# Sixteen-row edge loads, a half-precision inverse permutation, and a shorter last half group

## The diff under test

Each edge array is loaded as 112, 15 and 1 rows by three transfers in place of 127 and 1 by two. In the inverse permutation the slot and tile one-hots are 16-bit floats; as a 16-bit float holds whole numbers only up to 2048 exactly, the node number is shifted to -1600..-1 and 1..1600, both choices share it, and each choice has an accumulator of its own, so that some VectorE steps behind the products are added or changed. In the last group of the last stage the second half's two hidden layers are computed on 245 columns; that group is written out after the loop of TensorE, which runs over the other four.

```diff
--- before.py
+++ after.py
@@ -282,10 +282,14 @@
         hot_count = wk(10280, NX * NT)
         inv_i = [wk(10480 + a * 2 * NT, 2 * NT).bitcast(I32).rearrange("p (k t) -> p k t", k=2) for a in range(2)]
         inv_slot, inv_tile = [wk(10480 + a * 2 * NT, 2 * NT).rearrange("p (k t) -> p k t", k=2) for a in (2, 3)]
-        inv_id = wk(10480 + 8 * NT, 2 * NT).rearrange("p (k t) -> p k t", k=2)
+        inv_id = wk(10480 + 8 * NT, NT)
+        inv_late = wk(10480 + 9 * NT, NT)
         inv_v, inv_w, inv_empty, inv_own = [wk(10480 + 10 * NT + a * TE, TE) for a in range(4)]
-        inv_toh = wk(5120, 2 * NT * TE).rearrange("p (c t) -> p c t", t=TE)
-        inv_soh = [wk(8192 + a * P, P) for a in range(4)]
+        MID = NT * P // 2
+        assert MID <= 2048
+        inv_bank = [bank[7][:, k * 64:k * 64 + TE] for k in range(2)]
+        inv_toh = wk(5120, NT * TE).bitcast(F16).rearrange("p (c t) -> p c t", t=TE)
+        inv_soh = [wk(8192 + a * P, P // 2).bitcast(F16) for a in range(4)]
         xt = [wk(4096 + b * D, D) for b in range(XR)]
         xT = [wk(6912 + b * D, D) for b in range(2)]
         hp = [wk(7424 + b * H0, H0) for b in range(2)]
@@ -442,8 +446,11 @@
             full = (NT - 1) * P
             sp.wait_ge(const_set, NCONST)
             lastp = E // EC
+            even = lastp // 16 * 16
             for k, a in enumerate((dst, src, rel, wgt.bitcast(I32))):
-                sp.dma_start(ints[k][0:lastp, :], a[0:lastp * EC].rearrange("(p c) -> p c", c=EC)).then_inc(edges_in, 16)
+                for p0, p1 in ((0, even), (even, lastp)):
+                    sp.dma_start(ints[k][p0:p1, :], a[p0 * EC:p1 * EC].rearrange("(p c) -> p c", c=EC)
+                                 ).then_inc(edges_in, 16)
                 sp.dma_start(ints[k][lastp:lastp + 1, 0:E - lastp * EC],
                              a[lastp * EC:E].rearrange("(p c) -> p c", p=1)).then_inc(edges_in, 16)
             sp.dma_start(X3[:, 0:NT - 1, :], x[0:full, :].rearrange("(t p) d -> p t d", p=P)).then_inc(x_in, 16)
@@ -871,8 +878,8 @@
             totals_mm(3)
             for c in range(2 * NT):
                 pe.wait_ge(inv_oh, c + 1)
-                pe.matmul(bank[7][:, 0:TE], inv_soh[c % 4], inv_toh[:, c, :], start=(c == 0),
-                          stop=(c == 2 * NT - 1)).then_inc(inv_mm, 1)
+                pe.matmul(inv_bank[c // NT], inv_soh[c % 4], inv_toh[:, c, :], start=(c % NT == 0),
+                          stop=(c % NT == NT - 1)).then_inc(inv_mm, 1)
 
 
             e_regs = [pe.alloc_register(f"pe_e{k}") for k in range(3)]
@@ -933,7 +940,7 @@
                 hn = 2 * 4 * NX
                 yslot = [bank[4 + t // 2][:, (t % 2) * D:(t % 2 + 1) * D] for t in range(GT)]
 
-                def group(g):
+                def group(g, cols):
                     gg = g + NG
                     pe.wait_ge(xn_ok, gg + 1)
                     pe.wait_ge(hid_ok, LEAD + g * hn)
@@ -946,12 +953,12 @@
                         n = len(weights)
                         for j in range(2):
                             for k in range(n):
-                                mm = pe.matmul(bank[2 * (r % 2) + j][:, 0:HG], weights[k], source(k, j),
+                                mm = pe.matmul(bank[2 * (r % 2) + j][:, 0:cols[j]], weights[k], source(k, j),
                                                start=(k == 0), stop=(k == n - 1))
                             mm.then_inc(hid_mm, 1)
 
                     def x_in_cols(k, j):
-                        return xnT[:, k * GC + j * HG:k * GC + (j + 1) * HG]
+                        return xnT[:, k * GC + j * HG:k * GC + j * HG + cols[j]]
 
                     def first(e):
                         for c in range(KD):
@@ -961,7 +968,7 @@
                         pe.wait_ge(hid_ok, LEAD + g * hn + (8 * e + 4))
                         for c in range(KD):
                             hidden(e, 2 + c, [W1_sb[1][:, e, k, c * P:(c + 1) * P] for k in range(KD)],
-                                   lambda k, j: hid[:, e % 2, k, j * HG:(j + 1) * HG])
+                                   lambda k, j: hid[:, e % 2, k, j * HG:j * HG + cols[j]])
 
                     def outs(e):
                         pe.wait_ge(hid_ok, LEAD + g * hn + (8 * e + 8))
@@ -1002,8 +1009,9 @@
                                            start=True, stop=True)
                         mm.then_inc(y_mm, 1)
 
-                with pe.Fori(0, NG) as g:
-                    group(g)
+                with pe.Fori(0, NG - 1) as g:
+                    group(g, (HG, HG))
+                group(NG - 1, (HG, N - (NG - 1) * GC - HG))
 
 
             pe.wait_ge(wa_ok, 1)
@@ -1308,14 +1316,15 @@
 
                 def group(g, last):
                     turned_rows(g + NG, 0)
+                    cols = (HG, N - (NG - 1) * GC - HG) if last else (HG, HG)
                     for e in range(NX):
                         act.wait_ge(y_mm, LEAD + g * YM + (len(UNITS) * (e - 1) if e >= 2 else 0))
                         for c in range(4):
                             r = 4 * e + c
                             for j in range(2):
                                 act.wait_ge(hid_mm, g * hn + (2 * r + j + 1))
-                                o = hid[:, e % 2, c, j * HG:(j + 1) * HG]
-                                i_ = bank[2 * (r % 2) + j][:, 0:HG]
+                                o = hid[:, e % 2, c, j * HG:j * HG + cols[j]]
+                                i_ = bank[2 * (r % 2) + j][:, 0:cols[j]]
                                 q = 2 * e + c % 2
                                 act.activation(o, i_, ACT.Relu, bias=bn_t[:, c // 2, q:q + 1],
                                                scale=bn_s[:, c // 2, q:q + 1]).then_inc(hid_ok, 1)
@@ -1685,7 +1694,7 @@
             step.done(dve.tensor_copy(one_bank, ones[:, 0:1]))
             step.done(dve.tensor_copy(slots_bank, iota_slot[:, :]))
             step.settle()
-            dve.wait_ge(edges_in, 16 * 8)
+            dve.wait_ge(edges_in, 16 * 12)
             keys(0)
             dve.wait_ge(x_in, 32)
             all_stats(1)
@@ -1858,14 +1867,15 @@
             dve.wait_ge(xn_out, 16 * NG)
             step.done(dve.tensor_scalar(inv_i[0], place_x[:, :, :], P - 1, None, ALU.bitwise_and))
             step.done(dve.tensor_scalar(inv_i[1], place_x[:, :, :], 7, None, ALU.logical_shift_right))
-            step.done(dve.tensor_scalar(inv_id[:, 0, :], iota_b[:, :], float(P), node_id[:, 0:1], ALU.mult, ALU.add))
+            step.done(dve.tensor_scalar(inv_id, iota_b[:, :], float(P), node_id[:, 0:1], ALU.mult, ALU.add))
             step.done(dve.tensor_scalar(inv_own, iota_tile[:, 0:TE], float(P), node_id[:, 0:1], ALU.mult, ALU.add))
             step.settle()
             step.done(dve.tensor_copy(inv_slot, inv_i[0]))
             step.done(dve.tensor_copy(inv_tile, inv_i[1]))
-            step.done(dve.tensor_scalar(inv_id[:, 1, :], inv_id[:, 0, :], float(NT * P + 1), None, ALU.add))
-            step.done(dve.tensor_scalar(inv_id[:, 0, :], inv_id[:, 0, :], 1.0, None, ALU.add))
-            step.settle()
+            step.done(dve.tensor_scalar(inv_late, inv_id, float(MID), None, ALU.is_ge))
+            step.settle()
+            step.done(dve.scalar_tensor_tensor(out=inv_id, in0=inv_id, scalar=-float(MID), in1=inv_late,
+                                               op0=ALU.add, op1=ALU.add))
             step.done(dve.tensor_tensor(inv_toh, iota_tile[:, 0:TE].unsqueeze(1).to_broadcast([P, 2 * NT, TE]),
                                         inv_tile.rearrange("p k t -> p (k t)").unsqueeze(2)
                                         .to_broadcast([P, 2 * NT, TE]), ALU.is_equal))
@@ -1873,20 +1883,26 @@
             for c in range(2 * NT):
                 if c >= 4:
                     dve.wait_ge(inv_mm, c - 3)
-                dve.tensor_scalar(inv_soh[c % 4], iota_p[:, :], inv_slot[:, c // NT, c % NT:c % NT + 1],
-                                  inv_id[:, c // NT, c % NT:c % NT + 1], ALU.is_equal, ALU.mult).then_inc(inv_oh, 1)
+                dve.tensor_scalar(inv_soh[c % 4], iota_slot[:, :], inv_slot[:, c // NT, c % NT:c % NT + 1],
+                                  inv_id[:, c % NT:c % NT + 1], ALU.is_equal, ALU.mult).then_inc(inv_oh, 1)
             dve.wait_ge(inv_mm, 2 * NT)
-            step.done(dve.tensor_scalar(inv_v, bank[7][:, 0:TE], -1.0, None, ALU.add))
-            step.settle()
-            step.done(dve.tensor_scalar(inv_w, inv_v, float(NT * P), -float(NT * P), ALU.is_ge, ALU.mult))
-            step.done(dve.tensor_scalar(inv_empty, inv_v, 0.0, None, ALU.is_lt))
-            step.settle()
-            step.done(dve.tensor_tensor(inv_w, inv_w, inv_v, ALU.add))
-            step.done(dve.scalar_tensor_tensor(out=inv_empty, in0=inv_own, scalar=float(2 * NT * P + 1), in1=inv_empty,
-                                               op0=ALU.add, op1=ALU.mult))
-            step.settle()
```

(19 more changed lines are left out.)

## The computation

```python
x = x + rgcn(layernorm(x), src, dst, edge_type, edge_weight)   # 8 relations, block-diagonal weights
x = x + moe_top2(layernorm(x))      # 8 experts, 256 -> 512 -> 256, gelu; two best of each node
x = x + gat(layernorm(x), src, dst)                            # 4 heads of 64
# last stage: all 8 experts for every node
feat = jnp.mean(xl, axis=0); w = softmax(feat @ Wr + br)       # xl = layernorm(x)[None]
h = relu(bn(einsum('bfd,edh->bfeh', xl, W1) + b1))
h = relu(bn(einsum('bfeh,ehk->bfek', h, W2) + b2))
y = einsum('bfeh,ehd->bfed', h, Wo) + bo
x = x + einsum('bfed,fe->bfd', y, w)
```

## Baseline

| | before |
|---|---|
| median of 3 runs | 2834.62 us (2833.76 to 2834.99) |
| the profiled execution | 2839.62 us, its span 2837.8 us |
| PE busy | 2249.9 us (79%) |
| DVE busy | 1768.6 us (62%) |
| POOL busy | 1396.3 us (49%) |
| ACT busy | 1372.7 us (48%) |
| mean granted TensorE clock | 0.864 |

### One profiled run, no edit

How to read it: one execution, slowest core, us unless ns; L and a number is a source line. 1 busy time by engine, 2 the same in 40 slices (tenths; PEclk the granted TensorE clock), 3 DMA queues, 4 the chain that set the end, 5 groups by cost and what they waited for, 6 DMA issues and landing times.

```text
span 2837.8 us, 49332 instructions
## 1 busy us (share of the span) xinstructions
PE 2249.9 (79%) x13381; PEld 1597.5 (56%) x13382; DVE 1768.6 (62%) x4113; ACT 1372.7 (48%) x2816; POOL 1396.3 (49%) x1533
## 2 busy tenths in 40 slices
PE   0299977767767458997688876888888699999998
PEld 0044434434334348896466655666666577777776
DVE  3978988888888776424499995666666621222211
ACT  0186657666666221222666644555555343333433
POOL 1377747777776403653388885777777300000000
PEclk9999989999999757998755557888888799999999
DMA  2071004443333414665421142333333300000000
GB/s 68 15 285 72 1 21 135 122 124 97 99 100 96 61 47 130 200 212 154 120 47 47 47 134 72 107 107 106 106 107 107 49 1 9 0 9 9 0 9 8
DMA packets 122566, 229.98 MB, mean 81 GB/s; under 512 B 30154, under 2 KB 73728, under 8 KB 119168
## 3 DMA queue, kind: packets, MB, share of 16 engines
q0 software_dynamic: 52160, 125.40, 16.7%
q1 hardware_dynamic: 70336, 103.78, 11.4%
HBM read 184.71 MB, written 44.37 MB: 81 GB/s over the span
## 4 chain that ended last, share of the span: by engine, by line
PE 35%; POOL 22%; DVE 21%; issue 14%; DVEq 4%; DMA 2%; ACT 1%; SPq 1%; ACTq 0%; POOLq 0%
POOL arena L618 13%; PE banks L949 13%; PE banks L977 6%; DVE work L1616 6%; POOL arena L664 5%; DVE X L1737 4%; PE banks L903 4%; PE banks L894 3%; PE banks L789 3%; DVE work L1724 2%; DVE work L1615 2%; PE banks L805 2%; POOL arena L674 1%; DVEq L1710 1%; PE banks L855 1%
## 5 line engine op out<-in xcount | busy, mean ns | idle before, releaser
L618 POOL DMA_INDIRECT work<-relation_table,idx x416 | 396.5, 953 | 179.8 <-issue 121.4
L805 PE MATMUL banks<-work 128*128 128x416 f16 x1704 | 359.4, 356 | 145.7 <-DVE work L1616 140.7
L618 POOL DMA_INDIRECT arena<-gat_table,idx x416 | 394.3, 948 | 148.7 <-issue 126.3
L1234 ACT ACTIVATE work<-iota_tile,early 128x416 f16<-128x416 f16 x386 | 243.8, 632 | 235.0 <-PE banks L805 232.6
L1320 ACT ACTIVATE arena<-banks,bn_t,bn_s 128x320 f32<-128x320 f32 x320 | 196.4, 617 | 311.8 <-PE banks L949 311.5
L805 PEld LDWEIGHTS banks<-work 128*128 128x128 f16 x1704 | 134.4, 100 | 362.5 <-DVE work L1616 207.8
L1616 DVE SCALAR_TENSOR_TENSOR work<-banks,early 128x256 f16<-128x256 f32 (+1 forms) x576 | 314.6, 599 | 0.9 <-PE banks L805 0.9
L1098 PE MATMUL banks<-arena 128*128 128x260 f32 x832 | 294.7, 496 | 25.0 <-DVE work L2172 17.7
L2048 DVE SCALAR_TENSOR_TENSOR X<-banks,wf,X 128x256 f32 (+1 forms) x200 | 88.9, 480 | 350.0 <-PE banks L977 350.0
L630 POOL DMA_INDIRECT sorted_edges<-early x208 | 209.8, 1009 | 165.5 <-DVE early L1586 101.0
L2093 DVE TENSOR_REDUCE work<-banks 128x1024 f32 (+1 forms) x208 | 247.3, 1217 | 15.7 <-PE banks L1058 14.4
(11 more groups left out here) (332 smaller groups left out, 3845.0 us busy)
## 6 DMA issues: line engine op xcount, KB each, us to landing
arena<-in_L_ffn_W_dram SPq DMA_DIRECT2D x66, 512.0 KB, 3.7
relation_table<-work SPq DMA_DIRECT2D x25, 1024.0 KB, 3.9
work<-column_rows SPq DMA_DIRECT2D x104, 128.0 KB, 3.1
work<-relation_table,idx POOLq DMA_INDIRECT x416, 2.8
arena<-gat_table,idx POOLq DMA_INDIRECT x416
work<-routed_outputs SPq DMA_DIRECT2D x50, 128.0 KB, 2.7
arena<-in_L_ffn_W_dram SPq DMA_DIRECT2D x16, 256.0 KB, 6.5
sorted_edges<-early POOLq DMA_INDIRECT x208
```

Of the source, the lines that this page charges most:

```text
L618: pool.indirect_dma_start(dest[c][u], None, table, bass.IndirectOffsetOnAxis(ap=idx[:, at:at + 1], axis=0)).then_inc(arrived[c], 16)
L805: mm = pe.matmul(bank[at + f][:, 0:T], slot_oh[u][:, f * P:(f + 1) * P], tile_oh[u], start=(first and u == 0), stop=(last and u == 3))
L1234: step.done(act.activation(away[u - 1], iota_tile[:, :], ACT.Abs, scale=-1.0, bias=tiles[:, ds(j * 4 + u, 1)]))
```

## Measured

Change in run time: -1.7%.

The changed kernel takes 2786.22 us (median of 4 runs, 2785.08 to 2786.6) against 2834.19 us before (median of 4, 2833.08 to 2834.99): 48.0 us less. The ratio, after to before, is 0.9827, with a 95% interval of 0.9815 to 0.9839 (the two medians alone give 0.9831). The profiled execution of it took 2786.6 us, with a span of 2784.9 us; that of the kernel before took 2839.62 us, 5.4 us over its median, so the two spans differ by 52.9 us, 5 us more than the times do.

What follows compares the result with a forecast made beforehand. The prediction took three places on the chain that sets the end: start, inverse permutation and last group. Their 28 + 3.5 + 8 = 39.5 us gave 2795 us, range 2786 to 2804 us.

Steps and rivals of the forecast that it cites:

- the edge loads: Start: with 112 rows the load spreads over all sixteen transfer engines, VectorE starts near 18 us, not 46.41: 28 us.
- the chain of waits: From the sort keys into the sort and the gathers: the whole 28 us of the start should reach the end.
- the inverse permutation: Its 50 steps: TensorE drops out in 16 bits, VectorE remains at 0.35 us a step; 3.5 us net.
- the tail: Dependent steps at the end of the inverse permutation: longer, giving 0.5 us back.
- Its own way to end slower: TensorE's clock: its low stretch grows by 80 us, adding 48 us, 2843 us; chance of slower 0.02.
- The last group: Last stage, TensorE full: 128 instructions with 75 columns less at 0.86 ns a column, 8 us.
- Writing the group out: Last group of the last stage, written out after TensorE's loop: should cost nothing.

## Looking back

### Why the forecast had the direction and two sizes right, and one wrong

**The main cause is the edge loads.** Before, four loads of 127 rows of 392 numbers each ran one after another at 25 GB/s, with 6.6% of the sixteen transfer engines busy, the work of about one, and VectorE waited for the last of them until 46.4 us. Loaded as 112, 15 and 1 rows they were moved side by side, with 69.8% of the engines busy at a mean of 193 GB/s from 12 to 18 us (the first of the node rows among it), and the first sort instruction stood at 17.9 us, 28.6 us earlier. Put into the kernel before alone, this took it from 2836.65 to 2809.45 us (medians on one chip), 27.2 us, where the whole change gained 48.0 us in its own session. The forecast had named it, with 28 us. It had taken the single engine from the pace of a load; two more runs showed that the number of rows is the reason. With loads of 126, 1 and 1 rows the first sort instruction stood at 17.2 us and the kernel took 2786.02 us, and with the one-row loads moved behind all the others, and the 127 rows kept, nothing changed (2834.74 beside 2835.16 us).

The Trainium skill, "DMA: Bandwidth & Descriptors", section "Why a DMA increments its semaphore by 16 and not by 1", says that a transfer is split over the largest number of engines up to 16 that divides the outermost dimension on both of its sides, and gives 127 partitions as a case of one. The traces agree: 25 GB/s and a busy share of 6.6% for 127 rows, 193 GB/s for 112 rows and 196 GB/s for 126, both from 12 to 18 us. By its rule 126 rows use 14 engines; no view here counts them.

**The rest of the chain followed whole.** The forecast said that the chain of waits runs from the sort keys to the end, so that the gain at the start is kept. The times at which the same instruction starts in both profiles bear it out: the kernel after is 28.6 us ahead at the first sort instruction and at the first product of the sort, 33.9 us at the last sum of the first layer's gathers, and no less at any later place that was compared.

**The wrong step is the inverse permutation.** The forecast saw that TensorE paced its 50 steps, with two instructions in 0.43 us, and that one in 16 bits would take it out of the way. Then it said that VectorE would need 0.35 us a step, 4 us less for the 50, and with 0.5 us given back by the tail put this term at 3.5 us. VectorE's step is 0.22 us (11.25 us by 50) and the gain 9.8 us; alone in the kernel before, this part gave 11.7 us (2836.65 to 2824.98 us, interval 8 to 17). The 0.35 us took the duration of an operation for its pace: from 354 ns for 416 elements the forecast went to near 0.3 us for 128, and it added 0.05 us that no row shows. A second misreading made that look likely. The row with 50 operations of VectorE in 20.66 us, read as 0.41 us a step on VectorE, is a merged row: it holds VectorE's waits for TensorE as well, since only four one-hots can be ahead. VectorE's operations that wait for nothing overlap here: of 306 ns each, one starts every 0.22 us. The Trainium skill, "VectorE: DVE Perf Modes", section "Two Vector instructions with no wait between them", says that a held instruction starts only when every earlier one of VectorE has finished, where held means in the main that an operand starts in another group of 32 partitions than the one read or written before it. These operations all start at the first partition, so by that rule none is held; the 306 ns and the 0.22 us agree.

A run that made VectorE's operation long again (349 ns) and left TensorE in 16 bits settles the split: the 50 steps took 12.9 us in place of 11.2, so 1.7 us of the gain in the stretch are VectorE's shorter operation and 8.8 us are TensorE's second pass. TensorE was at half its clock there, as the windows of the kernel before show (busy us of the engines, granted clock, share and GB/s of the transfers):

```profile
980.00:1009.00 29.00, 0.00 (x0) 0.00 (x0) 25.55 (x110) 13.03 (x27) 0.00 (x0) 0.50 0.00 0
1009.00:1031.00 22.00, 18.91 (x89) 18.44 (x89) 17.67 (x76) 4.08 (x9) 0.00 (x0) 0.50 0.36 120
1031.00:1050.00 19.00, 13.58 (x63) 13.29 (x63) 9.33 (x74) 4.23 (x8) 0.00 (x0) 0.50 0.10 34
...
1061.40:1083.40 22.00, 21.58 (x100) 21.40 (x100) 17.03 (x50) 0.00 (x0) 0.00 (x0) 0.50 0.00 1
```

TensorE stands idle from 980 to 1009 us, and from there to the end of the inverse permutation its clock is at 0.50, 1.2 GHz, the left-out stretch from 1050 to 1061.4 us included. The changed kernel has 0.50 in the same stretches, so no part of the gain there is a change of clock. What the half clock cost is shown by another product in 32 bits, with weights of the same size, in the gates. Twenty of its instructions took 4.28 us at a granted clock of 0.50 and, in the last stage, 2.29 us at 1.00:

```profile
1036.10 4.28 PE L855 MATMUL banks<-Wr_sb,work 128*128 128x8 f32 x20
2725.25 2.29 PE L855 MATMUL banks<-Wr_sb,work 128*128 128x8 f32 x20
```

That is 0.21 and 0.11 us for one, and 0.21 us is also the pace in the inverse permutation. An estimate from these rows: at full clock two passes would have taken some 0.23 us a step, less than VectorE's 0.26 us with 32-bit data, and the second pass would have cost next to nothing. The forecast did not look at the clock of this stretch. Its own way to end slower, a longer low stretch of the clock, did not come: the mean is 0.864 in both.

**The last group** was forecast at 8 us, from 0.86 ns a column and 128 instructions, and gave 7.8 us in the profiles and 7.3 us alone (2836.65 to 2829.31 us, interval 4 to 10). Writing the group out cost nothing that shows.

**What stays open** is small. Start, inverse permutation and last group make 46.2 us by the profiles, and the times say 48.0. The profiles show a further 5.4 us in the sort and the gathers of the first layer (131 to 978 us before). Three more profiled kernels with early loads gained 4.3, 5.5 and 6.2 us there, and three with the loads of before 0.1, 2.9 and 3.7 us, all against one profiled execution of the kernel before that took 5.4 us more than its median. That points to a gain of one to three us in that stretch which the earlier start brings. The granted clock differs as well: in the gathers (404 to 978 us) it was 0.91 in the kernel before and in the profile that gained 0.1 us, and 0.92 or 0.93 in all six others, with either loads. No run isolated a gain of the loads there or a mechanism for it, and runs of the kernel before differ by 6 us among themselves (2833.41 to 2839.51). The forecast's sum of 39.5 us is 8.5 us short of the 48.0: 6.3 us of that are the undersized inverse permutation, 1.8 us the open part, and the other two places 0.4 us. That is why the measured time lies at the low end of the forecast's 2786 to 2804 us.

### What to carry to other kernels

Look at the number of rows of every plain load ahead of the first compute: 127, which no number up to 16 but 1 divides, kept each load at the rate of one transfer engine, and a queue that stood for 7.6 to 8.8 us at an issue was the sign of it; one row split off mended it. In a loop between two engines, take an engine's pace from the distance between starts where it waits for nothing, and never from one operation's duration or from a merged row that holds its waits. And read the granted clock of the stretch before pricing TensorE: in this short serial stage behind an idle stretch each pass took 0.21 us, where products with weights of the same size took 0.11 us at full clock.

### What the runs showed of the hardware

- The issuing queue stood once two loads of 127 rows were under way: with all four issued in a row the first two took 0.35 and 0.47 us, and the third and fourth stood for 8.80 and 7.96 us.
- TensorE's granted clock was 0.50 (1.2 GHz) in the idle stretch from 980 to 1009 us of the kernel before and stayed there from 1009 to 1050 us, in which TensorE was busy for 32.5 of 41 us.
- VectorE's operation of 128 elements with two per-row scalars took 306 ns with 16-bit data on both sides and 346 to 349 ns with a 32-bit input, and the distance between starts was 0.22 and 0.26 us.
- In 32 bits at half clock a product of 58 columns occupied TensorE for 0.216 us per pass (21.59 us by 100) and one of 8 columns for 0.214 us (4.28 by 20); in 16 bits the weight load took 104 ns in place of 333.
